# Repeating beta over its head's rows with a store and four loads instead of four products

## The chip, the core and the metric

The kernel runs on one core of one Trainium2 chip. The metric is device time in microseconds: the median of three runs before the change is 3999.11 us (3997.14 to 4000.43). Engines are called as in the profile: PE is TensorE, DVE is VectorE, ACT is ScalarE, POOL is GpSimd, and SP is the engine that issues the DMAs here.

## The reference

The input is normalised row by row, and then goes through a recurrent attention with 16 heads of 32 and through a feed-forward product with FP8 rounding; both results are added to the input. The part that the change touches prepares the recurrence:

```python
k = silu(x @ Wk);  v = silu(x @ Wv);  q = silu(x @ Wq)
log_f = log_sigmoid(x @ Wf1 @ Wf2)
gamma = -sigmoid(x @ Wg)          # one number for each row and head
k = l2norm(k)                     # over the 32 columns of a head
a = k * gamma[..., None]          # this product is what is changed
```

`x` is 8192 x 512. The recurrence then takes `q`, `k`, `v`, `a` and `log_f` step by step over the 8192 rows. The kernel calls sigmoid(x @ Wg) `beta`; `a` is `-beta * k`, with each head's beta repeated over the 32 columns of the head.

## The kernel before

Three phases follow one another, with a barrier between them: `project`, `chunks`, `finish`. `project` makes `q`, `k`, `v`, `a`, `log_f` and the feed-forward rows and stores them in scratch tensors in DRAM; `chunks` runs the recurrence; `finish` normalises and multiplies by the last weights. Ahead of the first phase POOL writes a few constant matrices.

`project` works on 16 blocks of 512 rows (`BT`), four to a turn of its loop. The last eight blocks also make `q`, since only the last third of the rows is put out. Columns lie on partitions: `kn`, `av`, `kr` and their like are 128 x 4 x 512, where the 4 (`NG`) are groups of four heads. Each engine has its own list of instructions for a block, written by hand, and they are held together by semaphores alone; nothing plans the order.

In one block the engines do this, in the order of their lists:

- PE: transposes of the normalised rows (L634), the small product with `wsm` that gives `f1`, `g1` and beta's argument (L640, 80 columns), four products with `wf2` for `z` (L650), `wk` and `wv` and, in the last eight blocks, `wq` (L640), four products with `ones_bd` for the norms of `k` (L660), four rows of the feed-forward product (L668), and four products of the constant `spread` with beta (L674). `spread` has a -1 where a row's head and an output column's head agree, so that one product repeats beta with its sign over a group's 128 partitions. A product of float32 shows as two records for each instruction.
- ACT: empties PE's banks `psA`, four in turn: the transposes, the small product, `kr` (silu of the `wk` products), `vt`, `qt`, and at the end `yb` (L481), the feed-forward rows. In between it computes logarithms of sigmoids (`bg`, `lz`), beta (L453), and the reciprocal norms `kss` (L475, L476).
- DVE: empties the banks `psD`: `z` (L557), `kss` (L580) and, by a multiplication with `kn`, the four parts of `av` (L589). After `av` come four scans `g9` (L596), which open the list of the next block's `z`. L562 and L567 are `scalar_tensor_tensor` instructions, two operands from SBUF and a scalar, as the new one is.
- POOL: the FP8 rounding (L376 to L381), `k2` (L383), `kn` (L387), then eight sums `yb` and `yo` (L393, L394) that finish the feed-forward rows. L376 is the first instruction of the next block.
- SP: all DMAs, in one queue of instructions: the load of the next block's `x`, then the stores of `g1`, `vt`, `qt`, `kn`, `av`, `g9` and the finished rows, each behind a wait for its data.

The wait that DVE has in front of `av`, and what announces `av`:

```python
dve.wait_ge(kn_ready.sem, kn_ready.at(n, 1) + 1)
dve.wait_ge(stored_a, n * 32 + 1)
```

ACT waits for `a_ready` and `kn_ready` of the block before when it starts `kr`; PE waits for ACT's `act_free` before it writes a bank of `psA` again.

Of the kernel before, what the change touches and what calls it, by code (L numbers as in the profile page):

```python
# [4 lines left out]
F32 = mybir.dt.float32  # L5
BF16 = mybir.dt.bfloat16
U32 = mybir.dt.uint32
ALU = mybir.AluOpType
ACT = mybir.ActivationFunctionType

P = 128
T = 8192
D = 512
KD = D // P
HD = 32
H = D // HD
NG = D // P
HG = H // NG
# [4 lines left out]
BT = 512  # L23
# [16 lines left out]
G0 = 2 * HD  # L40
# [70 lines left out]
def settle(eng, passed):  # L111

    eng.sem_inc(passed, 1)


def program(nc, x_d, Wq_d, Wk_d, Wv_d, Wf1_d, Wf2_d, Wg_d, Wo1_d, Wo2_d, lnw_d, Wout_d,
            kern_d, sin_d, sk_d, bias_d, out_d):
    x_r = x_d.rearrange("a t d -> (a t) d")
    out_r = out_d.rearrange("a t d -> (a t) d")
    scratch = {m: nc.dram_tensor(f"{m}_scr", shape, F32).ap() for m, shape in dict(  # L120
        src=(NQ * NG, P, NP, SW),
        rec=(NQ * NG, P, NP, PU * RWQ),
        gq=(NQ * NG, P, NP, PU * RWQ),
        lv=(NQ * NG, P, NP, 2 * PU * MI),
        o=(HG, T, NG * HD),
        g1=(HD, T),
    ).items()}
    with ExitStack() as top:
        consts = make_constants(nc, top)

        def phase(run, *args):
            sems = Semaphores()
            with ExitStack() as ctx:
                run(nc, sems, ctx, *args)
            sems.clear(nc)

        phase(project, consts, scratch, x_r, out_r, Wq_d, Wk_d, Wv_d, Wf1_d, Wf2_d, Wg_d, Wo1_d,
              kern_d, sin_d, sk_d, bias_d)
        weights = {m: top.enter_context(nc.sbuf_tensor(f"w_{m}", shape, F32)) for m, shape in dict(
            wout=(P, KD, D), wo2=(HD, D), lnw=(P, KD), g1=(HD, T)).items()}  # L140
        phase(chunks, consts, scratch, weights, Wo2_d, lnw_d, Wout_d)
        phase(finish, consts, scratch, weights, out_r)


def make_constants(nc, top):

    ident = top.enter_context(nc.sbuf_tensor("ident", [P, P], F32))
    ones_bd = top.enter_context(nc.sbuf_tensor("ones_bd", [P, HG, HD], F32))

    spread_all = top.enter_context(nc.sbuf_tensor("spread", [P, NG, HG, HD], F32))  # L150
    spread = spread_all[G0:G0 + H]
    made = top.enter_context(nc.semaphore("consts_made"))
    with nc.Block() as block:
        @block.gpsimd
        def _(pool):
            pool.memset(ident[:], 0.0).then_inc(made, 1)
            pool.memset(ones_bd[:], 1.0).then_inc(made, 1)
            pool.memset(spread_all[:], 0.0).then_inc(made, 1)
            pool.wait_ge(made, 3)
            pool.affine_select(out=ident[:], in_=ident[:], compare_op=ALU.not_equal, fill=1.0,  # L160
                               base=0, pattern=[[-1, P]], channel_multiplier=1).then_inc(made, 1)
            pool.affine_select(out=ones_bd[:], in_=ones_bd[:], compare_op=ALU.is_ge, fill=0.0,
                               base=0, pattern=[[-HD, HG], [0, HD]], channel_multiplier=1).then_inc(made, 1)
            pool.wait_ge(made, 5)
            pool.affine_select(out=spread, in_=spread, compare_op=ALU.not_equal, fill=-1.0,
                               base=0, pattern=[[-HG, NG], [-1, HG], [0, HD]],
                               channel_multiplier=1).then_inc(made, 1)
            pool.wait_ge(made, 6)
            pool.affine_select(out=ones_bd[:], in_=ones_bd[:], compare_op=ALU.is_ge, fill=0.0,
                               base=HD - 1, pattern=[[HD, HG], [0, HD]], channel_multiplier=-1).then_inc(made, 1)  # L170
            pool.wait_ge(made, 7)
    return dict(ident=ident, ones_bd=ones_bd, spread=spread)

# [7 lines left out]
def project(nc, sems, ctx, consts, scratch, x_r, out_r, Wq_d, Wk_d, Wv_d, Wf1_d, Wf2_d, Wg_d, Wo1_d,  # L183
# [7 lines left out]
    def sem(name):  # L191
        return sems.new(nc, f"{tag}_{name}")

    NT = BT // P
    NB = QT // BT
    ident, ones_bd, spread = consts["ident"], consts["ones_bd"], consts["spread"]
    wk, wv = sb("wk", [P, KD, D]), sb("wv", [P, KD, D])
    wq = sb("wq", [P, KD, D])
    wsm, wf2 = sb("wsm", [P, KD, G0 + H]), sb("wf2", [HD, D])
# [14 lines left out]
    bg, beta = (sb(m, [P, BT])[G0:G0 + H] for m in ("bg", "beta"))  # L214
    kr, k2, kn, av = (sb(n, [P, NG, BT]) for n in ("kr", "k2", "kn", "av"))
# [10 lines left out]

    JA, JQ = 4 + 1 + 4 + 4 + 4, 4
    Q0 = OUT0 // QT
    JD = 12
    PB = BT // PT  # L230
    assert BT % PT == 0
    assert NB * JA % 4 == 0 and JQ % 4 == 0
# [31 lines left out]
    yo_ready = Count(sem("rows_ready"), NT)  # L264
    stored_y = sem("stored_rows")
    stored_k, stored_a, stored_v, stored_lf, stored_q, stored_g = (sem(f"stored_{n}") for n in ("k", "a", "v", "lf", "q", "g"))
    g1_ready = Count(sem("gate_rows_ready"), 1)
    act_self, pool_self = sem("act_steps"), sem("pool_steps")
    dve_steps = sem("dve_steps")
# [15 lines left out]
    with nc.Block() as block:  # L285
        def store_block(sp, i, s, has_q):
            n = i * NB + s
            it = i * NG

            def store_pieces(first, w, t, stored):  # L290

                for c in range(PB):
                    sp.dma_start(scratch["src"][bass.ds(it, NG), :, s * PB + c, first:first + w].rearrange("g p t -> p g t"),
                                 t[:, :, c * w:(c + 1) * w]).then_inc(stored, 16)

            sp.wait_ge(g1_ready.sem, g1_ready.at(n, 1) + 1)
            settle(sp, passed_sp)
            sp.dma_start(scratch["g1"][:, bass.ds((i * NB + s) * BT, BT)], g1).then_inc(stored_g, 16)
# [99 lines left out]
        def _(act):  # L398
# [12 lines left out]
            def turn(i, has_q, last):  # L411
                J = JA + (JQ if has_q else 0)

                for s in range(NB):
# [35 lines left out]
                    ch.link(act.activation(lz[:], lz[:], ACT.Exp, scale=-1.0))  # L450
                    act.activation(lz[:], lz[:], ACT.Ln, bias=1.0).then_inc(lz_ready.sem, 1)
                    act.wait_ge(blm_ready.sem, blm_ready.at(n, 1) + 1)
                    act.activation(beta, yg, ACT.Exp).then_inc(beta_ready.sem, 1)  # L453
                    act.wait_ge(a_ready.sem, n + 1)
                    act.wait_ge(kn_ready.sem, n + 1)
# [37 lines left out]
        def _(dve):  # L493
# [48 lines left out]
            def turn(i, has_q, last):  # L542
                for s in range(NB):
# [5 lines left out]
                    def bank():  # L549
                        dve.wait_ge(dve_psum.sem, dve_psum.at(n, job[0] + 1) + 1)  # L550
                        job[0] += 1
                        return psD[(s * JD + job[0] - 1) % 4]

# [30 lines left out]
                        rows(n + 1, 1 - b, norm)  # L584

                    dve.wait_ge(kn_ready.sem, kn_ready.at(n, 1) + 1)
                    dve.wait_ge(stored_a, n * 32 + 1)
                    for g in range(NG):
                        dve.tensor_tensor(av[:, g, :], bank()[:], kn[:, g, :], ALU.mult).then_inc(dve_free.sem, 1)  # L589
                    dve.wait_ge(dve_free.sem, dve_free.at(n, 12 + 3) + 1)  # L590
                    dve.sem_inc(a_ready.sem, 1)

                    dve.wait_ge(lf_ready.sem, lf_ready.at(n, 1) + 1)
                    for g in range(NG):
# [17 lines left out]
        def _(pe):  # L612
            def turn(i, has_q):
                J = JA + (JQ if has_q else 0)
                for s in range(NB):
# [9 lines left out]
                    def bank_d():  # L625
                        pe.wait_ge(dve_free.sem, dve_free.at(n, jd[0]) + 1)
                        jd[0] += 1
                        return psD[(s * JD + jd[0] - 1) % 4]

# [35 lines left out]
                    for j in range(NT):  # L665
# [2 lines left out]
                            last = nc.tensor.matmul(ps[:], xq[:, kd, j * P:(j + 1) * P], kq[:, kd, :],  # L668
                                                    start=(kd == 0), stop=(kd == KD - 1))
                        last.then_inc(act_psum.sem, 1)  # L670
                    pe.wait_ge(beta_ready.sem, beta_ready.at(n, 1) + 1)
                    for g in range(NG):
                        ps = bank_d()
                        nc.tensor.matmul(ps[:], spread[:, g].rearrange("p h c -> p (h c)"), beta,  # L674
                                         start=True, stop=True).then_inc(dve_psum.sem, 1)
                    assert ja[0] == J and jd[0] == JD

            with pe.Fori(0, Q0) as i:
# [953 lines left out]
```

## Time and profile before

| | |
|---|---|
| median of three runs | 3999.11 us |
| profiled execution | 3991.56 us, its span 3989.8 us |
| PE busy | 3421.1 us (86%) |
| DVE busy | 2421.7 us (61%) |
| ACT busy | 1915.0 us (48%) |
| POOL busy | 647.8 us (16%) |
| projection | 0 to 1041 us: PE 939.92, ACT 561.41, POOL 604.26, DVE 485.50 us busy |
| mean granted clock of TensorE | 0.883; 0.92 in the projection |

The span is the time from the first to the last instruction of one profiled execution; the profiled execution's own time lies 1.76 us above it. A timeline's row has the start in us from the span's start, the duration, the engine, the line, the operation with the tiles that it writes and reads, and a count. What stands in brackets at the end is how long the engine was idle before, and what released it. Rows of consecutive like instructions are merged into one, with the time from the first's start to the last's end. The ends of PE's records are modelled, so neighbours overlap a little.

### The profile page before, as it was taken

Reading aid. Unit: us, or ns where it says so; the run is one execution under the profiler, and the core shown is the slowest. Engines: PE = TensorE matmul, PEld = TensorE weight load, DVE = VectorE, ACT = ScalarE, POOL = GpSimd, SP = SyncE. Lnnn points to the kernel's source line nnn. Section 1 sums busy time; section 2 is a strip of 40 time slices with the busy share of each in tenths; the row PEclk is TensorE's granted clock in tenths of the full one; section 3 lists DMA queues with packets and bytes.
Section 4 is the critical chain, followed back from the end, with each engine's and each line's share of the span. In section 5 each row is a group of like instructions: output and inputs, shape, how many; then the busy total and the mean of one; then the engine's idle time right before and its main releaser. Section 6 shows DMA issues by size and latency. Waiting matters only on the chain. (4 is left out here: it accounts for less than half of the span.)

```text
span 3989.8 us, 216208 instructions
## 1 busy us (share of the span) xinstructions
PE 3421.1 (86%) x96308; PEld 2322.1 (58%) x96308; DVE 2421.7 (61%) x4274; ACT 1915.0 (48%) x4641; POOL 647.8 (16%) x321
## 2 busy tenths in 40 slices
PE   6999999999434999999999988888889888887878
PEld 3443344444234777777776766766767676665643
DVE  5555535344587977787786796867768677720023
ACT  4655645455222555555544545545545554433234
POOL 4667655556300000000000000000000000000000
PEclk9999999999666999999998999989889898867568
DMA  3333323332453654655554554645546465422223
GB/s 116 109 110 120 130 86 127 100 107 99 138 180 106 216 196 172 213 197 174 204 184 167 197 188 164 205 146 190 167 152 207 150 196 172 144 79 82 69 77 105
DMA packets 334634, 592.89 MB, mean 149 GB/s; under 512 B 93491, under 2 KB 178783, under 8 KB 334293
## 3 DMA queue, kind: packets, MB, share of 16 engines
q1 hardware_dynamic: 329433, 582.60, 44.5%
q10 hardware_dynamic: 4988, 7.76, 0.6%
q8 instruction: 96, 1.57, 0.2%
q14 instruction: 117, 0.96, 0.1%
HBM read 279.53 MB, written 277.17 MB: 140 GB/s over the span
## 5 line engine op out<-in xcount | busy, mean ns | idle before, releaser
L1006 ACT ACTIVATE c_scur<-c_psP 128x64 f32<-128x64 f32 x2047 | 457.4, 223 | 1133.4 <-PE c_psP L1307 605.3
L1302 PE MATMUL c_psP<-c_scur,c_mb 64*32 64x64 f32 (+1 forms) x16512 | 795.2, 217 | 151.8 <-ACT c_scur L1006 74.8
L1302 PEld LDWEIGHTS c_psP<-c_scur,c_mb 64*32 64x32 f32 x16512 | 526.4, 113 | 454.5 <-issue 365.3
L1329 PE MATMUL c_psD<-c_lqx,c_rr 32*32 32x48 f32 x16384 | 445.6, 217 | 175.9 <-DVEq L1205 152.7
L1329 PEld LDWEIGHTS c_psD<-c_lqx,c_rr 32*32 32x32 f32 x16384 | 347.0, 112 | 234.8 <-issue 191.4
L986 POOL COPY c_save<-c_save 128x64 f32<-128x64 f32 x34 | 10.6, 313 | 2693.0 <-ACTq L1013 2690.2
L834 DVE TENSOR_TENSOR c_tmp<-c_tl 128x120 f32<-128x120 f32 (+14 forms) x480 | 408.0, 850 | 54.6 <-DVE c_rec L1224 40.5
L1329 PE MATMUL c_psC<-c_lqx,c_r 32*32 32x24 f32 x16384 | 408.7, 190 | 11.6 <-issue 11.6
L836 DVE TENSOR_TENSOR c_tl<-c_tl,c_tmp 128x120 f32<-128x120 f32 (+14 forms) x480 | 408.5, 851 | 16.6
L1362 PE MATMUL c_psM<-c_ysb,c_ld 32*64 32x48 f32 x16384 | 380.0, 234 | 0.5 <-issue 0.5
L1342 PE MATMUL c_psY<-c_rc,c_tt 32*32 32x48 f32 x16384 | 322.2, 223 | 55.8 <-DMA c_rc<-rec_scr 44.3
L1329 PEld LDWEIGHTS c_psC<-c_lqx,c_r 32*32 32x32 f32 x16384 | 363.9, 114 | 9.7 <-issue 9.6
L1307 PE MATMUL c_psP<-c_scur,c_mb 64*16 64x32 f32 x8320 | 344.8, 204 | 3.5 <-issue 3.5
L1362 PEld LDWEIGHTS c_psM<-c_ysb,c_ld 32*64 32x64 f32 x16384 | 313.3, 144 | 40.7 <-issue 2.1
L1342 PEld LDWEIGHTS c_psY<-c_rc,c_tt 32*32 32x32 f32 x16384 | 248.4, 118 | 103.1 <-issue 71.6
L1357 PE MATMUL c_psM<-c_gq,c_eye 32*64 32x384 f32 x2048 | 252.6, 564 | 27.6 <-issue 27.2
L1307 PEld LDWEIGHTS c_psP<-c_scur,c_mb 64*16 64x16 f32 x8320 | 241.8, 104 | 5.6 <-issue 5.6
L640 PE MATMUL p_psA<-p_xnT,p_wv 128*128 128x512 f32 x512 | 230.3, 609 | 16.1 <-ACT p_kr L426 16.0
L640 PE MATMUL p_psA<-p_xnT,p_wk 128*128 128x512 f32 x512 | 241.4, 633 | 0.0
L1194 DVE TENSOR_TENSOR c_rr<-c_src,c_en 128x512 f32<-128x512 f32 x128 | 88.6, 692 | 227.6 <-PE c_psC L1329 207.6
L580 DVE TENSOR_SCALAR p_kss<-p_psD 128x512 f32<-128x512 f32 x64 | 44.3, 691 | 283.0 <-PE p_psD L660 282.3
L1060 ACT ACTIVATE c_mb<-c_psM 128x768 f32<-128x768 f32 x256 | 207.5, 811 | 15.6 <-PE c_psM L1362 7.8
(198 smaller groups left out, 5201.2 us busy)
## 6 DMA issues: line engine op xcount, KB each, us to landing
lv_scr<-c_lv SPq DMA_DIRECT2D x128, 512.0 KB, 6.0
c_ld<-lv_scr SPq DMA_DIRECT2D x128, 512.0 KB
gq_scr<-c_gq SPq DMA_DIRECT2D x128, 384.0 KB, 7.0
rec_scr<-c_rec SPq DMA_DIRECT2D x128, 384.0 KB, 4.8
c_rc<-rec_scr SPq DMA_DIRECT2D x128, 384.0 KB, 3.7
c_gq<-gq_scr SPq DMA_DIRECT2D x128, 384.0 KB
c_src<-src_scr SPq DMA_DIRECT2D x64, 656.0 KB, 6.2
c_src<-src_scr SPq DMA_DIRECT2D x64, 528.0 KB, 6.0
```

The source lines that it names most:

```text
L640: last = nc.tensor.matmul(ps[0:rows, :], w(kd), xnT[:, b, kd, :], start=(kd == 0), stop=(kd == KD - 1))
L834: ch.link(eng.tensor_tensor(t, col, row, ALU.mult))
L836: ch.link(eng.tensor_tensor(acc, acc, t, ALU.add))
L1006: act.activation(by_side(scur[:, (k + 1) % 2]), states, ACT.Copy).then_inc(s_done, 1)
L1060: act.activation(mb[:, us, :, 0:yw].rearrange("p u h x -> p h u x"), psM[:].rearrange("p (h x) -> p h x", h=2)[:, :, 0:RB * yw].rearrange( ...
L1194: dve.tensor_tensor(rr[0][:].rearrange("p u (c s m) -> p (u c) s m", c=2, m=2), kk, nn, ALU.mult)
L1302: last = nc.tensor.matmul(psP[rows, 2 * HD * a + v.start:2 * HD * a + v.stop], mb[side, k, a, 0:HD], scur[side, k % 2, v], start=True, sto ...
L1307: last = nc.tensor.matmul(psP[side.start:side.start + CH, y:y + HD], mb[side, k, h // 2, HD:RWQ], scur[side, k % 2, h // 2 * HD:(h // 2 + ...
L1329: last = nc.tensor.matmul(ps[r, o:o + n], rr[k][r, u], lqx[r, u, x:x + n], start=True, stop=True)
L1342: last = nc.tensor.matmul(psY[r, o:o + yw], tt[r, u], rc2[r, u * RWQ:u * RWQ + yw], start=True, stop=True)
L1357: nc.tensor.matmul(psM[side, x:x + RB * yw], eye[r], gq2[r, half * RB * yw:(half + 1) * RB * yw], start=True, stop=False)
L1362: last = nc.tensor.matmul(psM[side, x:x + yw], ld2[r, half * RB + u], ysb[r, half, u * yw:(u + 1) * yw], start=False, stop=(u == RB - 1))
```

## The change

The four products with `spread` go, with the constant itself. Beta, 16 heads x 512 rows, is stored to a new scratch tensor of 16 x 8192 in DRAM. When the store has landed and the last block's `av` has been stored, four loads follow, one for each head of a group: each reads one row of the scratch tensor for every group and writes it to the 32 partitions of that head in `av`. DVE then multiplies `av` in place by -1 and by `kn` in one instruction of 2048 elements a partition, behind waits for `kn_ready` and `beta_in`. ACT waits before it writes beta for the store of the block before. The sign, which was in `spread`, is now the scalar -1.

```diff
+        beta=(H, T),
...
-            pool.memset(spread_all[:], 0.0).then_inc(made, 1)
-            pool.wait_ge(made, 3)
+            pool.wait_ge(made, 2)
...
-            pool.affine_select(out=spread, in_=spread, compare_op=ALU.not_equal, fill=-1.0,
-                               base=0, pattern=[[-HG, NG], [-1, HG], [0, HD]],
-                               channel_multiplier=1).then_inc(made, 1)
...
-    JD = 12
+    JD = 8
...
+            t0 = (i * NB + s) * BT
+            sp.wait_ge(beta_ready.sem, beta_ready.at(n, 1) + 1)
+            settle(sp, passed_sp)
+            sp.dma_start(scratch["beta"][:, bass.ds(t0, BT)], beta).then_inc(beta_stored, 16)
+            sp.wait_ge(stored_a, n * (PB * 16) + 1)
+            settle(sp, passed_sp)
+            sp.wait_ge(beta_stored, n * 16 + 16 + 1)
+            settle(sp, passed_sp)
+            for h in range(HG):
+                sp.dma_start(av[h * HD:(h + 1) * HD], scratch["beta"].rearrange("(g h) t -> h g t", h=HG)[h:h + 1, :, bass.ds(t0, BT)]
+                             .to_broadcast([HD, NG, BT])).then_inc(beta_in, 16)
             sp.wait_ge(g1_ready.sem, g1_ready.at(n, 1) + 1)
...
+                    act.wait_ge(beta_stored, n * 16 + 1)
                     act.activation(beta, yg, ACT.Exp).then_inc(beta_ready.sem, 1)
...
-                    dve.wait_ge(stored_a, n * 32 + 1)
-                    for g in range(NG):
-                        dve.tensor_tensor(av[:, g, :], bank()[:], kn[:, g, :], ALU.mult).then_inc(dve_free.sem, 1)
-                    dve.wait_ge(dve_free.sem, dve_free.at(n, 12 + 3) + 1)
-                    dve.sem_inc(a_ready.sem, 1)
+                    dve.wait_ge(beta_in, n * (NG * 16) + NG * 16 + 1)
+                    dve.scalar_tensor_tensor(out=av[:], in0=av[:], scalar=-1.0, in1=kn[:], op0=ALU.mult, op1=ALU.mult).then_inc(a_ready.sem, 1)
...
-                    pe.wait_ge(beta_ready.sem, beta_ready.at(n, 1) + 1)
-                    for g in range(NG):
-                        ps = bank_d()
-                        nc.tensor.matmul(ps[:], spread[:, g].rearrange("p h c -> p (h c)"), beta,
-                                         start=True, stop=True).then_inc(dve_psum.sem, 1)
```

DVE's list around `av`, at the end of a block, before. L539 are the last normalised rows (`xn`), L589 is `av`, L596 the scans of `g9`:

```order
L539 TENSOR_SCALAR p_xn<-p_x,p_mv,p_rs 128x512 x3
L550 REGISTER_ALU [waits p_stored_a,p_kn_ready]
L589 TENSOR_TENSOR p_av<-p_psD,p_kn 128x512 [waits p_dve_psum_full]
L550 REGISTER_ALU
L589 TENSOR_TENSOR p_av<-p_psD,p_kn 128x512 [waits p_dve_psum_full] x2
...
L596 SCALAR_TENSOR_TENSOR p_g<-p_keep,p_g 128x576 [waits p_dve_psum_free,p_lf_ready]
L596 SCALAR_TENSOR_TENSOR p_g<-p_keep,p_g 128x576 x3
```

The same place with the change, where L546 are the rows, L595 is `av` and L600 the scans:

```order
L546 TENSOR_SCALAR p_xn<-p_x,p_mv,p_rs 128x512 x3
L594 ISA [waits p_kn_ready]
L595 SCALAR_TENSOR_TENSOR p_av<-p_av,p_kn 128x2048 [waits p_beta_in]
L600 SCALAR_TENSOR_TENSOR p_g<-p_keep,p_g 128x576 [waits p_lf_ready]
L600 SCALAR_TENSOR_TENSOR p_g<-p_keep,p_g 128x576 x3
```

Four instructions that read PE's bank and `kn` have become one that reads `av` and `kn`; the wait on `stored_a` has left DVE, and the scans no longer wait for `av`'s end.

SP's list at the start of a block, before. L331 loads the next block's `x`, L298 stores `g1`, L293 the pieces of `vt`:

```order
L331 ISA [waits p_rows_ready]
L331 DMA p_x<-in_L_attn_x 128x4x512
L296 REGISTER_ALU
L298 ISA [waits p_gate_rows_ready]
L298 DMA g_scr<-p_small 32x512
L293 ISA [waits p_silu_v_ready]
L293 DMA src_scr<-p_vt 128x4x256
```

And with the change, where L337 loads `x`, L294 stores beta, L300 is one of the four repeating loads, L304 stores `g1` and L288 `vt`:

```order
L337 ISA [waits p_rows_ready]
L337 DMA p_x<-in_L_attn_x 128x4x512
L292 REGISTER_ALU
L294 ISA [waits p_beta_ready]
L294 DMA beta_scr<-p_beta 16x512
L295 ISA
L297 ISA [waits p_stored_a]
L300 DMA p_av<-beta_scr 32x4x512 [waits p_beta_stored]
...
L304 DMA g_scr<-p_small 32x512 [waits p_gate_rows_ready]
L288 ISA [waits p_silu_v_ready]
L288 DMA src_scr<-p_vt 128x4x256
```

The store of beta, three waits and four loads have come between the load of `x` and the store of `g1`; everything behind them on SP keeps its order.

## Rows read from the trace of the kernel before

**Rows 1.** Timeline of PE, one block: start, us, engine, line, [idle <- releaser].

```profile
596.67 3.60 PE L660 MATMUL p_psD<-p_k,ones_bd 128*128 128x512 f32 x8
...
603.65 3.69 PE L674 MATMUL p_psD<-p_beta,spread 16*128 16x512 f32 x8
607.81 3.58 PE L634 MATMUL p_psA<-ident,p_xn 128*128 128x128 f32 x16 [0.46 <-ACT p_yb L481]
...
618.75 3.69 PE L650 MATMUL p_psD<-p_small,p_wf 32*128 32x512 f32 x8 [0.85 <-ACT p_small L426]
...
637.97 14.00 PE L640 MATMUL p_psA<-p_xnT,p_wv 128*128 128x512 f32 x32
...
665.54 1.02 PE L660 MATMUL p_psD<-p_k,ones_bd 128*128 128x512 f32 x2
```

**Rows 2.** Timeline of ACT in the same block.

```profile
607.09 3.09 ACT L481 ACTIVATE p_yb<-p_psA,p_osc 128x512 bf16<-128x512 f32 x4
...
625.72 1.91 ACT L449 ACTIVATE p_lz<-p_z 128x2048 f32<-128x2048 f32 x1 [3.77 <-DVEq L559]
...
635.38 0.63 ACT L453 ACTIVATE p_beta<-p_small 16x512 f32<-16x512 f32 x1
...
637.32 2.06 ACT L426 ACTIVATE p_kr<-p_psA 128x512 f32<-128x512 f32 x4
```

**Rows 3.** Timeline of DVE in the same block.

```profile
611.97 2.48 DVE L589 TENSOR_TENSOR p_av<-p_psD,p_kn 128x512 f32<-128x512 f32 x4 [8.12 <-POOL p_kn L387]
614.60 8.51 DVE L596 TENSOR_TENSOR_SCAN p_g<-p_keep,p_g 128x576 f32<-128x576 f32 x4
623.14 2.48 DVE L557 TENSOR_SCALAR p_z<-p_psD 128x512 f32<-128x512 f32 x4
625.77 1.90 DVE L562 SCALAR_TENSOR_TENSOR p_small<-p_small,p_bg 16x512 f32<-16x512 f32 x1
634.10 2.29 DVE L567 SCALAR_TENSOR_TENSOR p_g<-p_z,p_lz 128x2048 f32<-128x2048 f32 x1 [6.43 <-ACT p_lz L451]
```

**Rows 4.** Timeline of POOL in the same block.

```profile
607.41 4.53 POOL L387 TENSOR_TENSOR p_kn<-p_kr,p_kss 128x2048 f32<-128x2048 f32 x1 [24.88 <-ACT p_kss L476]
611.91 1.14 POOL L393 TENSOR_TENSOR p_yb<-p_yb,p_bias 128x512 bf16<-128x512 bf16 x1
...
619.81 2.09 POOL L394 TENSOR_TENSOR p_yo<-p_yb,p_x 128x512 f32<-128x512 bf16 x1
621.86 2.20 POOL L393 TENSOR_TENSOR p_yb<-p_yb,p_bias 128x512 bf16<-128x512 bf16 x1
...
625.24 1.89 POOL L376 CAST p_xb<-p_xnT 128x2048 bf16<-128x2048 f32 x1
627.34 5.64 POOL L378 TENSOR_SCALAR p_vq<-p_xb,p_rsc 128x2048 f32<-128x2048 bf16 x1 [0.21 <-POOL p_xb L376]
```

**Rows 5.** Timeline of PE, the `wv` products of two other blocks.

```profile
107.00 14.00 PE L640 MATMUL p_psA<-p_xnT,p_wv 128*128 128x512 f32 x32 [1.68 <-ACT p_kr L426]
386.14 15.70 PE L640 MATMUL p_psA<-p_xnT,p_wv 128*128 128x512 f32 x32 [3.38 <-ACT p_kr L426]
```

**Rows 6.** Windows: stretch, us, busy (PE, PEld, DVE, ACT, POOL), PEclk, DMA share, GB/s.

```profile
387.00:390.30 3.30, 3.30 (x5) 1.35 (x4) 3.11 (x10) 0.56 (x2) 3.15 (x1) 0.50 0.00 0
107.00:110.30 3.30, 3.30 (x8) 1.62 (x9) 3.29 (x5) 1.41 (x3) 2.30 (x1) 1.00 0.00 0
```

**Rows 7.** Timeline of SP's issues in the first block.

```profile
626.88 1.30 SPq L298 DMA_DIRECT2D g_scr<-p_small  x1
652.74 0.92 SPq L293 DMA_DIRECT2D src_scr<-p_vt  x2
```

**Rows 8.** DMA issues in the projection: count, KB each, median us to landing.

```profile
p_x<-in_L_attn_x SPq DMA_DIRECT2D x16, 1024.0 KB, 8.8
```

**Rows 9.** Timeline of POOL at the start.

```profile
2.56 0.72 POOL L165 TENSOR_SCALAR_AFFINE_SELECT spread<-spread 16x512 f32<-16x512 f32 x1
```

**Rows 10.** Timeline of SP at the projection's end.

```profile
1041.08 0.37 SPq L318 DMA_DIRECT2D out<-p_yo  x1
```

More of the change, by code:

```diff
@@ L148, in make_constants @@
     ones_bd = top.enter_context(nc.sbuf_tensor("ones_bd", [P, HG, HD], F32))
-    spread_all = top.enter_context(nc.sbuf_tensor("spread", [P, NG, HG, HD], F32))
-    spread = spread_all[G0:G0 + H]
     made = top.enter_context(nc.semaphore("consts_made"))
@@ L163, in _ @@
                                base=0, pattern=[[-HD, HG], [0, HD]], channel_multiplier=1).then_inc(made, 1)
-            pool.wait_ge(made, 5)
-            pool.affine_select(out=spread, in_=spread, compare_op=ALU.not_equal, fill=-1.0,
-                               base=0, pattern=[[-HG, NG], [-1, HG], [0, HD]],
-                               channel_multiplier=1).then_inc(made, 1)
-            pool.wait_ge(made, 6)
+            pool.wait_ge(made, 4)
             pool.affine_select(out=ones_bd[:], in_=ones_bd[:], compare_op=ALU.is_ge, fill=0.0,
                                base=HD - 1, pattern=[[HD, HG], [0, HD]], channel_multiplier=-1).then_inc(made, 1)
-            pool.wait_ge(made, 7)
-    return dict(ident=ident, ones_bd=ones_bd, spread=spread)
+            pool.wait_ge(made, 5)
+    return dict(ident=ident, ones_bd=ones_bd)
 EXP_BITS = 0x7F800000
@@ L195, in project @@
     NB = QT // BT
-    ident, ones_bd, spread = consts["ident"], consts["ones_bd"], consts["spread"]
+    ident, ones_bd = consts["ident"], consts["ones_bd"]
     wk, wv = sb("wk", [P, KD, D]), sb("wv", [P, KD, D])
@@ L266, in project @@
     stored_k, stored_a, stored_v, stored_lf, stored_q, stored_g = (sem(f"stored_{n}") for n in ("k", "a", "v", "lf", "q", "g"))
+    beta_stored, beta_in = sem("beta_stored"), sem("beta_in")
     g1_ready = Count(sem("gate_rows_ready"), 1)
```

## The prediction

> **What bounds the kernel now.** The change touches only the projection, 16 blocks of 512 rows that take the first 1041 of 3989.8 us, so I read no average but one block, engine by engine, and followed what releases each wait until the chain closed on itself. In TensorE's timeline look at the period: the products with `ones_bd` (L660) start at 596.67 and again at 665.54, 68.87 us later [rows 1]. TensorE is busy nearly all that time, yet it isn't the bound. Its four products with `spread` (L674) end at 607.34 (603.65 + 3.69), and the transposes of the next block start only at 607.81, released by ScalarE's evacuation L481 [rows 1], whose first of four began at 607.09 [rows 2]: they need the bank that it empties.
>
> The chain that does close goes through four engines. L660 feeds the norms; ScalarE's L476 releases GpSimd's `kn` (L387, 607.41 to 611.94) [rows 4]; that releases VectorE's four products `av` (L589, 611.97 to 614.45); behind them stand four scans (L596, to 623.11) and four reads `z` (L557, to 625.62) [rows 3]. ScalarE, 3.77 us idle, starts `lz` (L449) at 625.72, then computes beta (L453, done at 636.01) and `kr` (from 637.32) [rows 2]. The first `kr` empties the bank for TensorE's `wv` products, which start at 637.97 and, with `wq`, lead to the next L660 [rows 1]. So a microsecond on VectorE between `kn` and `z` is a microsecond per block, and one on TensorE behind L660 is not, as long as L481 is later.
>
> **What goes.** 128 records of L674, 3.69 us a block. They lie beside ScalarE's work ahead of L481; without them TensorE is done at 603.65 and waits 4.16 us for L481, instead of 0.46 [rows 1]. I count them at nothing. What is late next is L481, at once. The cover is the other way round too: `z` starts at 623.14 [rows 3] while its last product (L650) ends at 622.44 [rows 1], and is read by the fourth `z`, some 1.9 us after the first. If the longer idle time lowered TensorE's clock in the transposes and the small product, 2.5 us could be lost before `z` is late; past that, each microsecond is 15 over the loop.
>
> **What comes on the DMA queue.** Beta is ready at 636.01 [rows 2]. SP has by then issued the load of `x` and used to issue `g1` at 626.88; its next store, `vt`, comes at 652.74 [rows 7]. Now beta's store, its landing, and four repeats stand ahead of `g1`. Not one of these is in the trace. Dear bound: the store and all four repeats land one after the other, each at the 8.8 us that 1 MB of `x` needs to land [rows 8], done at 680.0. `kn` of that block ends at 611.94 + 68.87 = 680.81, so even that fits; in a block without `wq` the distance is shorter by 13.5 us and it would not. Cheap bound: five issues of about half a us each behind the store and nothing to wait for. I take the row nearest in size: 1 MB of repeats like one `x`, 8.8, and 8.8 for the store, done at 653.6, with 27 us to spare, or 13 us in the short blocks. So it costs nothing; uncovered it would cost its excess per block. Queued behind SP's new waits are `g1` and `vt`: `g1` goes out up to 27 us later, and `vt` perhaps 1; both are waited for by ScalarE only in the next block, when it rewrites these tiles.
>
> **What comes on VectorE.** This is the term that counts. Four products of 512 that read one operand from PSUM and one from SBUF become one instruction of 2048 whose two operands both lie in SBUF, in the same form as L567 and L562. L567, with nothing beside it on GpSimd, takes 2.29 us [rows 3], against 2.48 for the four. But L562, of only 512 elements, takes 1.90: it starts at 625.77 and ends at 627.67 [rows 3], 0.54 behind the end of GpSimd's L376 (625.24 + 1.89 = 627.13) [rows 4]. It stood until GpSimd's instruction was over. L589 doesn't: it runs beside GpSimd's L393 at 0.62 apiece.
>
> Exactly there, GpSimd goes on from `kn` to the sums of the finished rows: L393 starts at 611.91 and ends at 613.05, 0.06 ahead of VectorE's start at 611.97 [rows 3, 4]. So the new instruction should stand until 613.05 and then need at most 4 x 0.54 = 2.16: it ends at 615.21, not 614.45. Then the turns that the scans show already: a waiting GpSimd operation ends 0.95 behind VectorE's (624.06 against 623.11), and a waiting scan ends 1.21 behind GpSimd's (623.11 against 621.90) [rows 3, 4]. GpSimd's turn ends at 616.16, the first scan at 617.37. Before, it ended three such turns of 2.16 before the last, at 623.11 - 6.48 = 616.63. So the chain is later by 0.74 us a block. Bounds: -0.19 if the instruction is let in first (614.26 for 614.45), +0.89 if it pays all of 2.29 behind L393. I take 0.74, since its parts are of the same form at the same place.
>
> The Trainium skill ("SBUF — State Buffer", section "Who interferes with whom") says that a Vector instruction with two SBUF inputs contends with a GpSimd instruction that reads SBUF, that one with at most one SBUF input does not, and that whichever starts first keeps the shared ports for all of its length. L562 and L589 agree with both halves; by the full length (the +0.89 bound) the sum below would be 2.3 us higher.
>
> GpSimd itself is later by about 1.95 at the end of its eight sums: after `kn` it loses VectorE's 2.16 once. L376 and L378 move with it, L378's end from 632.98 to 634.93 [rows 4]; L567, which waits for ScalarE anyway, comes at about 634.8, so nothing more is lost. At the end of the projection the last rows leave through `out` at 1041.08, the last store issued [rows 10], so there 1.95 counts instead of 0.74.
>
> **Start.** GpSimd's constants, which stand before everything, lose a memset and one select of 0.72 us [rows 9]. I take the select alone, -0.7; the memset lies partly beside the others, and two more semaphores have to be raised.
>
> **Sum.** 15 x 0.74 = 11.1 over the loop, + 1.95 at the end, - 0.7 at the start: +12.3. The profiled execution took 3991.56 (span 3989.8 and 1.76 around it), 7.55 under the median of 3999.11; so 4003.9 there, and 4011.4 for the median.
>
> The clock moves this. Where `wv` waited 3.38 us for `kr` its 32 records took 15.70, and where it waited 1.68 they took 14.00 [rows 5]: 1.70 lost, on the chain. The granted clock behind the long wait was 0.50, the lower level of 1.2 GHz, and behind the short one 1.00 [rows 6]. Four of the blocks show such a loss, each behind a wait of about 3 us; the others waited up to 1.68 or not at all. Each wait may grow by 0.74 with the chain, so a wait of 1.68 becomes 2.4, between the rows; and the phase of everything shifts. From four losses fewer (-6.8) to eleven more (+18.7); I take none, since most waits stay under those that paid.
>
> **Rivals.**
> 1. VectorE is let in first, or isn't held at all: 0.06 us decide. For it: the two starts are nearly together. Against: `kn` and L393 follow each other on the same engine, and VectorE has to see the semaphore first. Then the instruction ends at 614.26, the chain moves by -0.19 to 0 a block (-2.9 to 0), GpSimd's sums end some 2.1 later, the start gives 0.7: -1.5 to +1.4, 3998 to 4001. It decides as soon as L393 starts behind the new instruction. By the skill's rule, that issue order decides who waits, this is the other of the two outcomes.
> 2. The clock: the longer waits restart `wv` at the low clock in six more blocks, 6 x 1.70 = 10.2 on top: 4022. For it: four blocks show it already. Against: half the blocks have no wait there.
> 3. TensorE is the bound after all and the 16 x 3.69 = 59 us come back: 3940. For it: how busy it is. Against: the 0.46 wait for L481 and a period that closes without L674.
>
> **How the numbers follow.** The forecast has 0.62, rival 1 0.22, rival 2 0.10, rival 3 0.06. A difference under 0.2%, 8 us, can't be told from none here. Of the forecast, 0.47 lies over 4007 and 0.15, with losses of the clock gone, within; rival 1 gives 0.20 within and 0.02 faster. So slower 0.57, same 0.35, faster 0.08. The forecast's own range is 4004 (the four losses gone) to 4020 (five more); to hold rival 1 and most of rival 2 it becomes 3992 to 4024.
>
> **What would show it.** In the new profile the multiplication of `av` lasts about 3.2 us and ends 2.1 to 2.2 behind the first L393; 2.3 and an L393 of over 3 us would be rival 1. The start of `lz` minus the end of `kn` grows from 13.78 to 14.5. TensorE waits some 4.2 us for L481 in nearly every block, and the period of blocks without a loss is 69.6 (with `wq`) instead of 68.87. The repeats land well before `kn`. A period that shrinks, or a multiplication that waits for the repeats, would make me wrong.

## The result

| | before | changed |
|---|---|---|
| median, us | 3999.77 | 4606.43 |
| runs, us | 3997.14 to 4016.53 | 4557.96 to 4654.57 |
| profiled execution, us | 3991.56 | 4557.96 |
| span, us | 3989.8 | 4556.3 |

The ratio is 1.1466, with a 95% interval of 1.1367 to 1.1565; it leaves out the run of 4654.57 us, which lay over 1.5% above the fastest, and goes by the means of the others. The forecast was 4011.4 us and the range ended at 4024. From the page of the changed kernel: the span, the engines' busy time, the granted clock in 40 slices, and the queue that carries instructions (packets, MB, share).

```profile
span 4556.3 us, 216015 instructions
PE 3622.1 (79%) x96180; PEld 2490.3 (55%) x96180; DVE 2426.4 (53%) x4226; ACT 1917.3 (42%) x4641; POOL 682.7 (15%) x319
PEclk9989999996679999999898667765767665566669
q8 instruction: 366, 6.00, 0.6%
```

And two lines of the page of before:

```profile
PEclk9999999999666999999998999989889898867568
q8 instruction: 96, 1.57, 0.2%
```

TensorE (PE) has 128 records of products fewer (64 products) and is busy 201 us longer (3421.1 before). The clock is as before up to slice 22 of 40 and then mostly between 0.5 and 0.7, and the instruction queue moves almost four times as much. So I cut both spans at the same places of the program. The columns are the stretch, its length, the busy time of PE, PEld, DVE, ACT and POOL, the granted clock, the DMA share and GB/s. Changed:

```profile
0.00:1062.00 1062.00, 886.69 (x2176) 390.58 (x2176) 488.64 (x556) 561.22 (x624) 637.63 (x233) 0.92 0.40 125
1062.00:2474.00 1412.00, 1177.69 (x46843) 924.97 (x46844) 1086.26 (x2007) 652.50 (x1931) 34.73 (x59) 0.91 0.53 182
2474.00:4016.00 1542.00, 1118.81 (x38011) 882.28 (x38012) 732.98 (x1451) 506.57 (x1596) 5.76 (x18) 0.65 0.38 116
4016.00:4556.30 540.30, 438.91 (x9158) 292.45 (x9156) 118.47 (x213) 196.99 (x491) 4.54 (x9) 0.71 0.28 85
```

Before:

```profile
0.00:1041.00 1041.00, 939.92 (x2304) 409.02 (x2304) 485.50 (x604) 561.41 (x624) 604.26 (x235) 0.92 0.33 110
1041.00:2444.00 1403.00, 1166.57 (x46843) 915.35 (x46844) 1085.52 (x2007) 652.78 (x1931) 34.66 (x59) 0.92 0.54 184
2444.00:3448.00 1004.00, 871.54 (x38039) 702.50 (x38037) 732.22 (x1451) 504.01 (x1599) 5.20 (x18) 0.90 0.55 174
3448.00:3989.80 541.80, 443.09 (x9132) 295.23 (x9124) 118.49 (x213) 196.82 (x490) 3.69 (x9) 0.70 0.28 85
```

The first row is the projection, the only phase that the change edits: 21 us longer. The third is where the rest went: 538 of the 566 us, with the same instructions (38,011 and 38,039 records of products on TensorE; DVE's and ACT's busy time equal to 3 us), at a clock of 0.65 instead of 0.90. It lies in the second phase, `chunks`, which the diff doesn't touch. There the work comes in 16 items, each of eight passes of a TensorE loop over `p`, followed by transposes. Several copies of the loop exist; the longest, with outputs, serves items 10 to 14, and a copy of its own item 15. The third row is just these six items, 48 passes.

What TensorE waits for in them, by line (busy, mean ns, idle before, releasers), changed and then before:

```profile
L1301 PE MATMUL c_psP<-c_scur,c_mb 64*32 64x32 f32 x6144 | 304.7, 226 | 215.5 <-issue 208.7 <-ACT c_scur L1005 2.6 <-ACT c_tl L1106 2.5
L1306 PE MATMUL c_psP<-c_scur,c_mb 64*16 64x32 f32 x6144 | 297.0, 220 | 111.3 <-issue 111.0
L1341 PE MATMUL c_psY<-c_rc,c_tt 32*32 32x48 f32 x6144 | 163.0, 260 | 63.0 <-issue 60.6
```

```profile
L1302 PE MATMUL c_psP<-c_scur,c_mb 64*32 64x32 f32 x6144 | 256.3, 203 | 58.8 <-issue 28.6 <-ACT c_scur L1006 21.7 <-ACT c_tl L1107 2.4
L1307 PE MATMUL c_psP<-c_scur,c_mb 64*16 64x32 f32 x6144 | 241.4, 197 | 3.5 <-issue 3.5
L1342 PE MATMUL c_psY<-c_rc,c_tt 32*32 32x48 f32 x6144 | 128.8, 231 | 33.7 <-DMA c_rc<-rec_scr 28.9 <-issue 2.7
```

"Issue" is time in which the engine waited for nothing that the profile shows. In these three lines it grows from 34.8 to 380.3 us, while the waits for ScalarE and for the DMA shrink. In a pass of the loop the holes are easy to see, since some stand in the middle of a row of like products. Timeline of TensorE in the changed kernel, the holes of the first half of one pass:

```profile
2989.82 0.42 PE L1301 MATMUL c_psP<-c_scur,c_mb 64*32 64x32 f32 x8 [4.41 <-issue]
2993.35 0.39 PE L1306 MATMUL c_psP<-c_scur,c_mb 64*16 64x32 f32 x6 [3.03 <-issue]
2998.77 0.52 PE L1341 MATMUL c_psY<-c_rc,c_tt 32*32 32x48 f32 x10 [1.53 <-issue]
3003.05 0.37 PE L1301 MATMUL c_psP<-c_scur,c_mb 64*32 64x32 f32 x6 [0.70 <-issue]
```

The pass of these holes and the one behind it, in windows, and the packets of the instruction queue in the first of the two (a ninth had started just ahead of the window; the second has none):

```profile
2985.00:3020.20 35.20, 23.85 (x810) 18.75 (x804) 13.79 (x29) 10.50 (x36) 1.09 (x3) 0.61 0.38 109
3020.20:3038.00 17.80, 16.77 (x798) 13.60 (x790) 15.94 (x30) 9.31 (x31) 0.00 (x0) 0.90 0.65 207
```

```profile
q8 instruction: 8, 0.13, 1.8%
```

A pass with packets takes 35.2 us, one without 17.8. Of the difference 10.3 us are idle time (11.35 against 1.03) and 7.1 are the same products at a lower clock. In the 42 passes behind the first of each item, 30 of the changed kernel are over 30 us long; of before, none.

The projection itself went nearly as worked out. A block like the one that the prediction spoke of, with DVE's multiplication, scans and reads, POOL's `kn` and first sums, PE's transposes, and ACT's `lz`:

```profile
553.83 3.22 DVE L595 SCALAR_TENSOR_TENSOR p_av<-p_av,p_kn 128x2048 f32<-128x2048 f32 x1 [7.71 <-POOL p_kn L393]
556.97 8.79 DVE L600 TENSOR_TENSOR_SCAN p_g<-p_keep,p_g 128x576 f32<-128x576 f32 x4
565.80 2.49 DVE L564 TENSOR_SCALAR p_z<-p_psD 128x512 f32<-128x512 f32 x4
```

```profile
549.27 4.52 POOL L393 TENSOR_TENSOR p_kn<-p_kr,p_kss 128x2048 f32<-128x2048 f32 x1 [24.75 <-ACT p_kss L483]
553.75 1.15 POOL L399 TENSOR_TENSOR p_yb<-p_yb,p_bias 128x512 bf16<-128x512 bf16 x1
554.98 3.09 POOL L400 TENSOR_TENSOR p_yo<-p_yb,p_x 128x512 f32<-128x512 bf16 x1
```

```profile
549.66 3.68 PE L638 MATMUL p_psA<-ident,p_xn 128*128 128x128 f32 x16 [4.09 <-ACT p_yb L488]
```

```profile
568.38 1.91 ACT L455 ACTIVATE p_lz<-p_z 128x2048 f32<-128x2048 f32 x1 [4.56 <-DVEq L566]
```

These answer to [rows 1, 3, 4]: one multiplication of 3.22 us stands for the four products of 2.48, and TensorE waits 4.09 us for the evacuation, where it had waited 0.46. On the DMA queue (issues, KB each, median us to landing) in the next block:

```profile
p_av<-beta_scr SPq DMA_DIRECT2D x4, 256.0 KB, 5.2
beta_scr<-p_beta SPq DMA_DIRECT2D x1, 32.0 KB, 1.6
```

### The profile page after: what moved, and what is told of

The parts are those of the page before. It is cut to its first block and busy times, and to the rows that moved or that the text cites. A ratio compares the mean times of both kernels' runs of the same rounds, so it can differ in the third digit from the quotient of the medians.

```text
span 4556.3 us, 216015 instructions
## 1 busy us (share of the span) xinstructions
PE 3622.1 (79%) x96180; PEld 2490.3 (55%) x96180; DVE 2426.4 (53%) x4226; ACT 1917.3 (42%) x4641; POOL 682.7 (15%) x319
## 5 line engine op out<-in xcount | busy, mean ns | idle before, releaser
L1301 PE MATMUL c_psP<-c_scur,c_mb 64*32 64x64 f32 (+1 forms) x16512 | 844.5, 225 | 306.8 <-issue 231.3
L1301 PEld LDWEIGHTS c_psP<-c_scur,c_mb 64*32 64x32 f32 x16512 | 558.5, 119 | 643.8 <-issue 544.6
L1328 PE MATMUL c_psD<-c_lqx,c_rr 32*32 32x48 f32 x16384 | 493.6, 232 | 168.2 <-DVEq L1204 155.5
L1306 PE MATMUL c_psP<-c_scur,c_mb 64*16 64x32 f32 x8320 | 399.1, 220 | 111.3 <-issue 111.0
L1328 PE MATMUL c_psC<-c_lqx,c_r 32*32 32x24 f32 x16384 | 456.0, 201 | 10.7 <-issue 10.7
L1341 PE MATMUL c_psY<-c_rc,c_tt 32*32 32x48 f32 x16384 | 362.5, 234 | 92.6 <-issue 67.5
L1328 PEld LDWEIGHTS c_psC<-c_lqx,c_r 32*32 32x32 f32 x16384 | 413.7, 128 | 12.1 <-issue 12.1
L1361 PE MATMUL c_psM<-c_ysb,c_ld 32*64 32x48 f32 x16384 | 415.1, 246 | 3.9 <-issue 3.1
L1306 PEld LDWEIGHTS c_psP<-c_scur,c_mb 64*16 64x16 f32 x8320 | 283.3, 115 | 122.9 <-issue 122.8
L1001 ACT ACTIVATE c_osb<-c_psP 128x256 f32<-128x256 f32 x260 | 99.6, 383 | 265.0 <-PE c_psP L1306 263.2
```

The costliest lines, as they stand in the source:

```text
L1001: done = act.activation(osb[:, b, k - OB + 1:k + 1].rearrange("p u x -> p (u x)"), psP[:, 2 * 2 * HD:(OB + 2) * 2 * HD], ACT.Copy)
L1301: last = nc.tensor.matmul(psP[rows, 2 * HD * a + v.start:2 * HD * a + v.stop], mb[side, k, a, 0:HD], scur[side, k % 2, v], start=True, sto ...
L1306: last = nc.tensor.matmul(psP[side.start:side.start + CH, y:y + HD], mb[side, k, h // 2, HD:RWQ], scur[side, k % 2, h // 2 * HD:(h // 2 + ...
L1328: last = nc.tensor.matmul(ps[r, o:o + n], rr[k][r, u], lqx[r, u, x:x + n], start=True, stop=True)
L1341: last = nc.tensor.matmul(psY[r, o:o + yw], tt[r, u], rc2[r, u * RWQ:u * RWQ + yw], start=True, stop=True)
L1361: last = nc.tensor.matmul(psM[side, x:x + yw], ld2[r, half * RB + u], ysb[r, half, u * yw:(u + 1) * yw], start=False, stop=(u == RB - 1))
```

## The experiments

**Theory A.** The products that went were code as well as work. Each product in float32 is four instructions (two MATMUL and two LDWEIGHTS records); 32 of them stood in the loops of the projection, with 32 register operations, so 160 instructions of TensorE went, and everything behind them moved to another place in the instruction stream. The unchanged loops of items 10 to 15 then no longer stay in the engine's instruction memory, and are fetched again in pass after pass. **Rival B:** the code of VectorE or SyncE, which also changed in length, is what misses. **Rival C:** the data moved: a new DRAM tensor, 2 KB a partition of SBUF freed, other semaphores.

Instructions are added as waits on a semaphore that is long satisfied, at the end of TensorE's part of the projection, where the engine is idle; two waits fill one instruction (e1's 320 show as 160 records).

```
             with pe.Fori(Q0, turns) as i:
                 turn(i, True)
+            for _ in range(320):
+                pe.wait_ge(small_in, 1)
```

**e1, the changed kernel with 160 instructions more.**

> The changed kernel with 320 waits that are already satisfied at the end of TensorE's part of the projection, where TensorE is idle: they are packed two to an instruction, so 160 instructions, which put TensorE's code of the later phases back to the distance from the start that it had before the change (32 products of four instructions each and 32 register operations had gone). Nothing else is altered. Theory A (the later phases lost time because TensorE's loops there stand at another place in its instruction memory and are fetched again in each iteration): 4005 to 4020 us, about 100 packets of 16 KB on the instruction queue, 16.7 us an iteration in the long loop. Rival B (the code of VectorE or SyncE moved): about 4606, 366 packets. Rival C (the new DRAM tensor, the SBUF freed, the semaphores' numbers): about 4606.

4014.41 us; ratio to before 1.0042 (1.0021 to 1.0063). The six items and the instruction queue:

```profile
2472.00:3476.00 1004.00, 869.87 (x38012) 701.55 (x38010) 733.12 (x1453) 503.98 (x1597) 5.37 (x18) 0.90 0.55 174
```

```profile
q8 instruction: 97, 1.59, 0.2%
```

The 538 us are gone, and the clock is 0.90 again, with all of the change in place. B and C fall: VectorE's and SyncE's code, DRAM, SBUF and semaphores are as in the changed kernel.

**e2, the kernel before with 96 instructions more** (`range(192)`), and nothing of the change.

> The kernel before the change with 96 instructions of satisfied waits at the same place (192 waits). By theory A 96 more is the same as 160 fewer if the memory works in blocks of 256 instructions: it becomes as slow as the changed kernel, 4550 to 4660 us with some 350 packets on the instruction queue. Rivals B and C, and any other effect of the change: 4000 us, since nothing of the change is in it.

4572.92 us; ratio 1.141 (1.1352 to 1.1467).

```profile
2451.00:4050.00 1599.00, 1146.65 (x38022) 908.27 (x38025) 733.47 (x1452) 506.30 (x1598) 6.45 (x18) 0.62 0.36 112
```

```profile
q8 instruction: 394, 6.46, 0.6%
```

**e3 and e4, the changed kernel with 84 and with 256 more.**

> The changed kernel with 84 instructions of satisfied waits. Theory A: another place of the same loops, between the slow one (0) and the one of before (160). If only the last part of a block decides, the loops are clear of it and the time is 4005 to 4020; if the slow stretch is wide, one of the two long loops (five passes, or one pass of the last item) still pays and the time is about 4110 or 4500. Rivals B and C: about 4606.

> The changed kernel with 256 instructions of satisfied waits: more than in the first run, but a whole block of 256, so that by theory A every loop stands at the same place inside its blocks as in the changed kernel: slow again, 4550 to 4660, some 360 packets. If the waits themselves help (by time, by keeping TensorE busy), or only the distance to the start counts: at most 4020.

e3: 3994.70 us, 96 packets, no long pass behind an item's first. e4: 4619.69 us, 394 packets, 33 long passes. So it isn't the waits, and not their number: 84 and 160 help, 256 don't. 256 instructions act as one block; a packet of the queue is 16 KB (1.57 MB in 96), so one packet for a block would be 64 bytes an instruction. The Trainium skill says the same of the size ("Runtime: NRT & Kernel Launch", section "Instruction fetch mechanics"): TensorE's instruction memory is 128 KiB, refilled in blocks of 256 instructions.

**e7, the changed kernel with 40 more.**

> The changed kernel with 40 instructions of waits: the long loop of items 10 to 14 now stands at 191, clear of the slow stretch if that is about 69 to 151, the one of item 15 at 109, inside it. Theory A with such a stretch: only the last eight iterations are long (about 35 us instead of 18), 4014 + 8 x 18 = about 4150 us, some 150 packets. If the place acts on the whole program at once, or the stretch is another: near 4010 or near 4600.

4016.04 us, 87 packets, no long pass behind an item's first: this expectation missed. It rested on a wrong count. I had taken every product for four instructions; the records show two for a transpose and two for a product in bf16 (88 MATMUL records in the stretch of the 80 transposes and eight products' records). Counted again, the two long loops begin at these places, modulo 256, from a zero that need not be a block's edge:

| run | items 10 to 14 | item 15 | long passes of 42 | six items, us |
|---|---|---|---|---|
| before, e1 | 87 | 101 | 0 | 1004 |
| changed, e2, e4 | 183 | 197 | 30, 33, 33 | 1542, 1599, 1589 |
| e3 | 11 | 25 | 0 | 997 |
| e7 | 223 | 237 | 0 | 973 |
| e6 (below) | 55 | 69 | 0 | 999 |

A pass is 392 products and 52 other instructions, 4 x 392 + 52 = 1620: six blocks and 84 instructions. So it touches eight blocks at 83 of the 256 places, those from 173 to 255 of a block, and seven at the others.

Where the edges of the blocks lie can be read from the trace of the changed kernel. In all 23 long passes behind an item's first in items 10 to 14, TensorE's records show holes ahead of the loop's instructions 24 and 280, counted from 0, and in most of them ahead of 536 and 792: 256 apart. (The second, third and fourth rows of the timeline above are the holes ahead of 24, 280 and 536; the first row is the hole behind the branch, ahead of instruction 0.) So a block begins 24 instructions behind the loop's first. The loop, at 183 in the table, begins at 232 of a block, and 49 have to be added to every place of the table. The holes in e10 (ahead of 46 and 302) and in the first passes of before and e7 agree with that within three instructions. Eight blocks are then touched from 124 to 206 of the table's count: every slow place lies inside, every clear one outside.

Theory A in this narrower form, that eight blocks don't stay and seven do, was put to three tests more.

**e10, the kernel before with 73 more**, which puts the loops at 160 and 174.

> The kernel before with 73 instructions of satisfied waits. TensorE's long loops are 1620 instructions, six blocks of 256 and 84 more, so they touch eight blocks at 83 of 256 places and seven at the others. Counted again (a transpose is two instructions, a product in float32 four), the loops were slow where they begin at 183 and 197 of a block, and clear at 223, 237, 11, 25, 55, 69, 87 and 101. If touching eight blocks decides, they are slow from somewhere between 102 and 140 to somewhere between 197 and 222. Here they begin at 160 and 174: slow, 4540 to 4660, some 350 packets or more. If the slow stretch is narrow and has another reason: near 4000.

4343.94 us, 295 packets, 22 long passes of 42.

```profile
2438.00:3807.00 1369.00, 1055.95 (x38009) 832.41 (x38007) 732.62 (x1452) 506.71 (x1597) 6.49 (x18) 0.71 0.41 130
```

Slow, as the count of blocks has it, but with fewer long passes than at 183 and below the time expected (4540 to 4660): most often every second pass is spared.

**e11, the loop made shorter at the slow place.** Nothing stands ahead; in items 10 to 15, 28 products a pass into `psC` are left out.

```
             for ps, o, k, x, n in (...):
+                if out_q and k == 1 and u < 7:
+                    continue
                 for r in heads:
```

> The changed kernel without any added wait, its long loop of items 10 to 14 beginning at 183 as there, but 112 instructions shorter: in items 10 to 15 seven of the sixteen products into psC are left out (28 products a pass). 1508 instructions beginning there touch seven blocks. If the number of blocks decides: no packet in a pass behind the first of an item, passes of 14 to 18 us, 3850 to 4015 us. If the place alone decides: passes of 33 to 35 us and over 4400 us.

4010.64 us, 95 packets, no long pass behind an item's first. The loop begins where it does in the changed kernel and is 1508 instructions long, so it touches seven blocks. The products left out are work too, but they aren't the 595 us: with them, at a good place (e1), the six items take 1004 us, and here 999.

**e12, the same loop where the whole item touches seven blocks.** In before, too, the first pass of items 11 to 14 takes 32 to 34 us with 8 packets; an item there is 1807 instructions with its transposes, and touches eight. In e11 it is 1695 and still touches eight; 90 instructions of waits ahead make it seven.

> The same shorter loop with 90 instructions of waits ahead, so that the whole item (1695 instructions with the transposes behind the passes) touches seven blocks and not eight. If that is the limit, the packets at each item's start go (8 or 9 in before, whose whole item touches eight), and the first pass of items 11 to 14 takes about 18 us instead of 32 to 34: 4 x 15 = 60 us less than e11. If the fetches at an item's start have another reason, the time is e11's within 20 us.

3921.31 us, 59 packets. First pass of item 11 in e11, and then in e12:

```profile
2625.80:2659.80 34.00, 23.52 (x718) 16.96 (x720) 16.40 (x44) 9.71 (x33) 0.00 (x0) 0.67 0.21 74
```

```profile
2615.80:2633.60 17.80, 15.67 (x721) 12.48 (x723) 13.56 (x35) 9.58 (x33) 0.00 (x0) 1.00 0.37 132
```

The first passes of items 11 to 14 all take 17.9 us, and the six items 931 us instead of 999. The whole run is 89 us shorter than e11, where 60 were expected; 21 of these lie outside the six items and weren't followed up. So the kernel before pays for this as well, some 15 us an item; how to write the loop with 112 instructions fewer and the full work wasn't tried.

**e5 and e6, GpSimd's sums behind the multiplication.** This tests the term of the projection that the sum rested on. e5 has 84 instructions of waits, e6 128.

```
                     pool.wait_ge(stored_y, n * 16 + 1)
+                    pool.wait_ge(a_ready.sem, a_ready.at(n, 1) + 1)
```

> As e3 (the changed kernel with 84 instructions of waits), and GpSimd begins the sums of the finished rows only when VectorE has multiplied av. The step of the prediction: the multiplication stood because GpSimd's first sum was let in ahead of it, so it now lasts 2.3 us instead of 3.2, the distance from the end of kn to the start of lz falls from 14.59 to 13.8 or 13.9, and 15 blocks give 10 to 12 us: 3982 to 3986 in the profiled run beside e3's 3994.70. Rival: the sums that come 2.3 us later hold a scan as much as they held the multiplication, and the distance stays near 14.6: 3995.

> The same with 128 instructions of waits: by the places tried so far (slow at 69 and 151 of a block of 256, clear at 55, 153, 229 and 235) both long loops, now at 23 and 197, are clear: no iteration of 35 us, and within 20 us of e5. If the slow stretch has other parts, one loop or both are at 35 us in most iterations.

e5: 3967.05 us, ratio 0.9907 (0.9878 to 0.9936); e6: 3969.81 us, 0.9916 (0.9883 to 0.9948). Both lie below both kernels, and e6's long loops stay too, though its places were named by the old count. VectorE and GpSimd in e5:

```profile
532.49 2.29 DVE L596 SCALAR_TENSOR_TENSOR p_av<-p_av,p_kn 128x2048 f32<-128x2048 f32 x1 [7.72 <-POOL p_kn L393]
534.70 7.83 DVE L601 TENSOR_TENSOR_SCAN p_g<-p_keep,p_g 128x576 f32<-128x576 f32 x4
```

```profile
535.00 2.00 POOL L400 TENSOR_TENSOR p_yb<-p_yb,p_bias 128x512 bf16<-128x512 bf16 x1 [2.54 <-DVE p_av L596]
```

The multiplication takes 2.29 us, as expected, but the gain is more than twice as large: the distance from the end of `kn` to the start of `lz` falls to 12.7 to 12.9, not to 13.8. The four scans take 7.83 instead of 8.79: now the first scan is let in ahead of the sum as well (it starts at 534.70, the sum at 535.00). The period falls from 56.1 and 69.7 to 54.3 and 67.8 to 68.8.

**e9, the same order in the kernel before.**

> The kernel before the change, in which GpSimd begins the sums of the finished rows only when VectorE has made av; TensorE's code is not touched. Theory D (of e5's gain of 1.9 us a block, 0.97 is that the first scan is no longer held by a sum, and that has nothing to do with the change): the period falls from 55.3 and 68.9 by about 1.0 and 15 blocks give 10 to 15 us: 3980 to 3990, so the change by itself gives nothing in either order. Rival: the gain needs the changed multiplication; then the period stays and the time is 3995 to 4003.

3992.68 us, ratio 0.9989 (0.9970 to 1.0007): no change; theory D falls. The distance from `kn` to `lz` does shrink, from 13.88 and 13.78 to 13.3 and 13.1, but the periods stay near 55 and 69. TensorE's rows of one block:

```profile
539.64 3.63 PE L635 MATMUL p_psA<-ident,p_xn 128*128 128x128 f32 x16 [0.46 <-ACT p_yb L482]
569.15 15.70 PE L641 MATMUL p_psA<-p_xnT,p_wv 128*128 128x512 f32 x32 [2.61 <-ACT p_kr L427]
```

It still waits only 0.46 us ahead of the transposes, and `wv` waits 2.61 us and then takes 15.70, as after the long wait in [rows 5]. So the changed multiplication and the order are worth 0.9% together, and the order alone nothing. Whether it is TensorE's four missing products a block or the one instruction that makes the difference was not separated.

**e8, without the store of beta and its repeats** (and with `z` in place of beta).

> As e1, without the store of beta, its four repeats and the waits for them; VectorE multiplies kn by z instead of the repeated beta, so beta has no part in the result. The step of the prediction: the queue's part is hidden, so the projection ends within 2 us of e1's and the distance from kn to lz stays 14.59; 4005 to 4020. Rival: the five transfers cost something by contention in each block; then the periods shrink by more than 0.2 us a block.

4020.32 us. The distance from `kn` to `lz` is 14.59 and the periods 56.1 and 69.7, as in e1: in a block without a loss of the clock the transfers cost nothing. The end of the projection came 7.4 us sooner than in e1, where at most 2 were expected, so this part of the expectation missed; e1 has six blocks with a loss and this run one. Whether the transfers have a part in that stays open.

## Why the prediction was wrong

The step that failed is the first: "The change touches only the projection, ... so I read no average but one block". From there the sum had terms for the projection alone, and all three rivals lay in it; the other 2949 us were taken as they were. The products of L674 were costed as time, 3.69 us a block, and not as 160 instructions that stand ahead of all of TensorE's later code. The place of that code was worth 538 us, 27 times the 20 that the projection lost, through fetches of the code in pass after pass and the lower clock behind them. Nothing in the list of what would show the prediction wrong looked behind the projection either. The rows for it were there: 38,000 records of products in the third stretch, the 8 packets at the first pass of an item, and first passes of 33 us where the others took 17 to 21.

By its other steps:

- **L674 worth nothing.** TensorE waits 4.09 us for L488, forecast 4.16, and the period grew. Right for the chain as it stood. It needn't hold when VectorE's part gets shorter: e5 gains and e9, which still has L674, doesn't; but they differ in the multiplication too.
- **The queue hides the transfers.** 1.6 us for the store and 5.2 for the repeats, where 8.8 each were allowed; the periods of e8 agree.
- **The multiplication.** 3.22 us, forecast about 3.2 (3.13 in the blocks without `wq`). It ends at 557.05, 2.15 behind the end of L399 (554.90), forecast 2.1 to 2.2. From the end of `kn` to `lz` 14.59, forecast 14.5: 0.80 a block instead of 0.74, so 12.0 instead of 11.1. The period with `wq` is 69.7, forecast 69.6. Rival 1, with 2.3 us, isn't seen in any block.
- **The end of the projection.** From the last `kn` to the last `out` 15.3 us instead of 13.4: 1.9, forecast 1.95.
- **The start: a wrong sign.** GpSimd's constants and VectorE's first work did come 1.2 us sooner. But in the first block of the changed kernel TensorE took 5.16 us for the eight records of products with `wf2` (3.69 in [rows 1]), the clock in that stretch being 0.71, and the first `kn` ended at 83.42 instead of 80.86: +2.6 where -0.7 was forecast (+1.5 in e1). The row of TensorE's timeline, and the stretch in windows:

```profile
33.52 5.16 PE L654 MATMUL p_psD<-p_small,p_wf 32*128 32x512 f32 x8 [0.76 <-ACT p_small L432]
```

```profile
33.50:38.60 5.10, 5.08 (x8) 1.70 (x8) 2.08 (x3) 3.16 (x4) 4.82 (x2) 0.71 0.00 0
```

- **The clock in the blocks.** The last `kn` came 17.7 us later; less 2.6 and 12.0 that leaves 3.1, where none was forecast and -6.8 to 18.7 allowed.

Together the projection's last `out` is issued 19.6 us later (1060.71 against [rows 10]), forecast 12.3. e1, which has the change and the old place, measures what the prediction was about: 1.0042 of before, some 17 us (8 to 25). Its median of 4014.41 lies 3 us from the forecast, but that is partly luck: its projection ends 17.6 us later, not 12.3, again by the start and the clock, and the chain's 0.8 a block is what was foreseen.

## What to carry to other kernels

An instruction that is removed or added moves all code behind it on its engine: before costing an edit by its block, look at the later loops of that engine, count their instructions (two records of each kind for a float32 product) and the blocks of 256 that they touch, and look at the instruction queue's packets in each stretch. When a phase that the diff doesn't touch gets slower with the same instruction counts and growing "issue" time, add satisfied waits ahead of it and see whether the time follows the place. And where VectorE and GpSimd take turns, try the order in which they are let in, since the length of one instruction is not all that hangs on it: with the changed multiplication one wait on GpSimd was worth 1.9 us a block between `kn` and `lz`. With the old one it shortened that distance by 0.6, and the time stayed.

## What the runs showed of the hardware

- TensorE keeps a loop of 1620 instructions that touches seven blocks of 256, with its branch back, without one packet in a pass (before, e1). When the loop touches eight, a long pass brings nine packets of 16 KB on average (270 in 30 passes of the changed kernel) and takes 34 to 38 us instead of 16.5 to 21. The Trainium skill ("Runtime: NRT & Kernel Launch", section "Instruction fetch mechanics") has the memory at 128 KiB, a FIFO of such blocks; the runs agree with the block, but of the eight that this makes a loop could rely on seven. The Trainium skill says there, too, that a taken branch whose target isn't in a window of two pages forces a fetch; in this loop on TensorE it doesn't, as the passes without a packet show. And the Trainium skill says there that crossing a block is mostly hidden; in the long pass shown it isn't, with 10.3 us more of holes for nine packets.
- Where the holes are, the granted clock is lower (0.61 in the pass shown, 0.90 in the next), and the same products then cost 7.1 us more. So what looks like a fall of the clock on the page began with the instruction queue: e1 has the same work at 0.90.
- Not settled: why, at a slow place, some passes are spared (12 of 42 in the changed kernel, 20 in e10), and why in e7 the first pass of every second item is. The edges of the slow places weren't tried: by the count they are 124 and 206 of the table, and the runs stood at 160 to 197 (slow) and at 223 and up, across the block's end, to 101 (clear).
